# A new order for the first batch of a decoder layer: score products, key scores, values and transposes

## What was changed

The first batch's order is written anew on all four engines. The query score products go through both token tiles of a head pair before the next pair (`i % 2`), and wait for the keys of their pair and the queries of their half instead of for all. The products of the third and fourth similarities move from ST0 to the four shared banks and later in time. Key scores of the first batch begin among the weight transposes; the value projection follows the scales; the output of the gates moves behind the projection. The last peak of the keys is read from the bank, not from its copy. For batch 2 the keys' rounders come early, the queries' after the second norm. The filler products move partly to AV0.

```diff
@@ -198,6 +198,5 @@
         plan(("cq", 1), "SA0")
-        plan(("sim", 2), "ST0")
-        plan(("sim", 3), "ST0")
         early = [("xt", 0), ("xt", 1), ("qk", 0), ("qk", 1), ("xt", 2), ("xt", 3)]
-        early += [("qk", n) for n in range(2, 8)] + [("v", n) for n in range(4)] + [("wt", n) for n in range(NWG)]
+        early += [("qk", n) for n in range(2, 8)] + [("v", n) for n in range(4)]
+        early += [("wt", n) for n in (0, 1, 2, 3, 8, 9)] + [("sim", 2), ("sim", 3)] + [("wt", n) for n in (4, 5, 7, 6)]
         for n, key in enumerate(early):
@@ -284,2 +283,3 @@
         amax_done, gmax_done = sem("amax_done"), sem("gmax_done")
+        last_peak = sem("peak_of_last_keys_read")
         scales_done = sem("scales_done")
@@ -288,3 +288,3 @@
         quantized = [sem(f"quantized_{n}") for n in "qkv"]
-        km_done = [sem(f"kmask_half{u}_written") for u in range(2)]
+        km_done = [sem(f"kmask_pair{hp}_written") for hp in range(HG // 2)]
         q_staged, q_moved = sem("queries_staged"), sem("queries_moved")
@@ -353,3 +353,3 @@
                     sp.dma_start(kmask[HD * hh:HD * (hh + 1), b % 2, hh:NH:HG, :],
-                                 k8[HD * hh:HD * (hh + 1), :, :]).then_inc(km_done[hh // 4], 16)
+                                 k8[HD * hh:HD * (hh + 1), :, :]).then_inc(km_done[hh // 2], 16)
 
@@ -412,4 +412,4 @@
 
-                if kind < 2 and b >= 2:
-                    pool.wait_ge(both_rounders_done, b - 1)
+                if kind < 2 and b > 2:
+                    pool.wait_ge(both_rounders_done, b - 2)
                 else:
@@ -437,4 +437,4 @@
                 else:
-                    for u in range(2):
-                        pool.wait_ge(km_done[u], 16 * 4 * b)
+                    for hp in range(HG // 2):
+                        pool.wait_ge(km_done[hp], 16 * 2 * b)
                     dst = k8[:, :, :]
@@ -473,4 +473,5 @@
             on_grid(1, 1)
+            pool.wait_ge(rounders_done[0], 2)
+            on_grid(0, 2)
             on_grid(1, 0)
-            on_grid(0, 2)
 
@@ -482,3 +483,5 @@
                 pool.tensor_tensor(x_sb[:, t, :], x_sb[:, t, :], bout[:], ALU.add).then_inc(bias_added, 1)
+            pool.wait_ge(rounders_done[1], 3)
             on_grid(1, 2)
+            on_grid(2, 1)
             def low_weights(first, last):
@@ -493,3 +496,2 @@
                 if b == 0:
-                    on_grid(2, 1)
                     inv_std(0, 1)
@@ -576,3 +578,3 @@
 
-                act.wait_ge(scales_done, 2 if kind < 2 else 3)
+                act.wait_ge(scales_done, 1 if kind < 2 else 3)
                 if b >= 1:
@@ -682,2 +684,4 @@
             for n in range(2, 8):
+                if n == 7:
+                    act.wait_ge(last_peak, 1)
                 qk_out(n)
@@ -685,3 +689,2 @@
                     tanh_sim(0)
-            values_out(0)
             similarities(1)
@@ -690,17 +693,29 @@
             scale_qkv(0, 0)
-            for n in range(1, 4):
-                values_out(n)
+            values_out(0)
+            context_q(1)
+            weigh_sim(0)
+            values_out(1)
             scale_qkv(1, 1)
-            context_q(1)
+            values_out(2)
+            values_out(3)
+            weights_out(0)
+            scale_qkv(1, 0)
+            weights_out(1)
+            weights_out(2)
+            scale_qkv(0, 2)
+            weights_out(3)
+            weights_out(8)
+            weights_out(9)
+            maxima_out(0, 0)
+            exponentials(0, 0, 2)
+            weights_out(4)
+            exponentials(0, 2, 3)
             similarities(2)
-            scale_qkv(1, 0)
+            exponentials(0, 3, 4)
             similarities(3)
-            weigh_sim(0)
-            for n in range(6):
-                weights_out(n)
-            scale_qkv(0, 2)
-            for n in range(6, NWG):
-                weights_out(n)
-            maxima_out(0, 0)
-            exponentials(0, 0, 6)
+            exponentials(0, 4, 5)
+            weights_out(5)
+            weights_out(7)
+            exponentials(0, 5, 6)
+            weights_out(6)
             maxima_out(0, 1)
@@ -710,13 +725,11 @@
             weights_out(NWG + 1)
+            scale_qkv(1, 2)
             exponentials(0, 10, 12)
             weights_out(NWG + 2)
+            scale_qkv(2, 1)
             attended(0, 0)
-            exponentials(0, 12, 14)
-            weights_out(NWG + 3)
-            exponentials(0, 14, NH)
+            exponentials(0, 12, NH)
+            maxima_out(1, 0)
             weights_out(NWG + 4)
-            gates_out()
-            scale_qkv(1, 2)
             attended(0, 1)
-            maxima_out(1, 0)
             scale_wout()
@@ -726,5 +739,2 @@
 
-                if second:
-                    scale_qkv(b + 2, 1)
-                    scale_qkv(b + 2, 0)
                 if b == 0:
@@ -732,4 +742,7 @@
                     attention_across(0)
+                    weights_out(NWG + 3)
                     exponentials(1, 2, 4)
+                    scale_qkv(2, 0)
                     maxima_out(1, 1)
+                    gates_out()
                     exponentials(1, 4, 8)
@@ -749,2 +762,5 @@
                 else:
+                    if second:
+                        scale_qkv(b + 2, 1)
+                        scale_qkv(b + 2, 0)
                     if nxt:
@@ -894,3 +910,3 @@
                 for i in range(first, last):
-                    g, t, hp = i // (2 * HG // 2), (i // (HG // 2)) % 2, i % (HG // 2)
+                    g, t, hp = i // (2 * HG // 2), i % 2, i // 2 % (HG // 2)
                     h = g * HG + 2 * hp
@@ -1025,2 +1041,7 @@
                 hf, kind, g = n // 4, (n // 2) % 2, n % 2
+                if n == 7:
+                    src = full(dve, ("qk", n))
+                    dve.tensor_reduce(amax[:, kind, 2 * hf + g:2 * hf + g + 1], src[:, :], AX.X, ALU.max,
+                                      apply_absolute_value=True).then_inc(last_peak, 1)
+                    break
                 m = abs_max(kind, 2 * hf + g, ("qk", n), qkraw[:, kind, g, hf * 512:(hf + 1) * 512])
@@ -1031,2 +1052,3 @@
             after(m)
+            dve.wait_ge(last_peak, 1)
             dve.tensor_reduce(amax3[:, 0:2], amax[:, 0:2, :], AX.X, ALU.max).then_inc(amax_done, 1)
@@ -1036,3 +1058,2 @@
             dve.tensor_scalar(gdiag[:, :], ident[0:2, 0:2], gmax[:, 0:1], None, ALU.mult).then_inc(gmax_done, 1)
-            m = abs_max(2, 0, ("v", 0), vraw[:, 0:2, :].rearrange("p t c -> p (t c)"))
             src = full(dve, ("mx", 1))
@@ -1046,4 +1067,7 @@
             quantize_first()
+            m = abs_max(2, 0, ("v", 0), vraw[:, 0:2, :].rearrange("p t c -> p (t c)"))
             m = abs_max(2, 1, ("v", 1), vraw[:, 2:4, :].rearrange("p t c -> p (t c)"))
+            topk_rounds(0, 6, 7)
             m = abs_max(2, 2, ("v", 2), vraw[:, 4:6, :].rearrange("p t c -> p (t c)"))
+            row_maxima(0, 0, 1)
             m = abs_max(2, 3, ("v", 3), vraw[:, 6:8, :].rearrange("p t c -> p (t c)"))
@@ -1051,5 +1075,6 @@
             dve.tensor_reduce(amax3[:, 2:3], amax[:, 2, :], AX.X, ALU.max).then_inc(amax_done, 1)
+            row_maxima(0, 1, 2)
             src = full(dve, ("mx", 2))
             release(dve.tensor_reduce(gmaxv[:, :], src[0:1, 0:P], AX.X, ALU.max), ("mx", 2))
-            rounders(1, 1)
+            row_maxima(0, 2, 3)
             src = full(dve, ("mx", 3))
@@ -1058,22 +1083,20 @@
             dve.reciprocal(inv3[:, 2:3], scale3[:, 2:3]).then_inc(scales_done, 1)
-            topk_rounds(0, 6, 7)
-            row_maxima(0, 0, 1)
+            rounders(1, 1)
+            row_maxima(0, 3, 8)
+            split_maxima(0, 0)
+            rounders(0, 2)
             rounders(1, 0)
-            row_maxima(0, 1, 9)
-            split_maxima(0, 0)
-            row_maxima(0, 9, 12)
-            rounders(0, 2)
-            row_maxima(0, 12, NSF)
+            row_maxima(0, 8, NSF)
             split_maxima(0, 1)
+            topk_rounds(0, 7, 8)
             row_maxima(1, 0, 2)
-            topk_rounds(0, 7, 8)
-            row_maxima(1, 2, 5)
             topk_rounds(0, 8, 9)
-            row_maxima(1, 5, 9)
+            row_maxima(1, 2, 4)
+            topk_rounds(0, 9, ROUNDS)
+            row_maxima(1, 4, 8)
             split_maxima(1, 0)
-            row_maxima(1, 9, 11)
-            topk_rounds(0, 9, ROUNDS)
             adjacency(0)
             rounders(1, 2)
-            row_maxima(1, 11, 13)
+            rounders(2, 1)
+            row_maxima(1, 8, 12)
 
@@ -1086,5 +1109,4 @@
                     heads_out(0)
-                    row_maxima(1, 13, NSF)
+                    row_maxima(1, 12, NSF)
                     split_maxima(1, 1)
-                    rounders_of_queries_and_keys(2)
                     residual1(0)
@@ -1093,2 +1115,3 @@
                     norm2(0)
+                    rounders(2, 0)
                     topk_rounds(1, 0, 2)
@@ -1123,3 +1146,3 @@
                 if b == 0:
```

(121 more changed lines are left out.)

## The computation

```python
q8, q_scale = act_quant(q)      # scale = max|q| / 448 over all batches; rounded to float8_e4m3
k8, k_scale = act_quant(k)
scores = einsum('bhqd,bhkd->bhqk', q8, k8) * (q_scale * k_scale) / sqrt(hd)      # 16 heads of 16
attn = softmax(scores)
out = einsum('bhqk,bhkd->bhqd', attn, v8) * v_scale       # then @ W_out + b_out
x = layernorm(x + out)
sim = ...                       # ctx_512: similarity of all pairs of tokens, 256 x 256
mask = sim >= (76th largest of its row)
A = sigmoid(sim) * mask; A = (A + A.T) / 2
x = layernorm(x + (1 - gamma) * x + gamma * A)
x = layernorm(x + experts(x))   # 8 experts, top 2 of them, and a shared one of 256
```

## Where the time went without the edit

| | |
|---|---|
| three runs, median (lowest to highest) | 237.45 us (236.42 to 237.47) |
| the profiled execution | 237.15 us, span 235.3 us |
| TensorE busy | 216.1 us, 92% |
| VectorE busy | 183.9 us, 78% |
| ScalarE busy | 119.0 us, 51% |
| GpSimd busy | 94.6 us, 40% |
| granted TensorE clock | 0.999 |

### One profiled run, no edit

The page is one execution under the profiler, slowest core; times in us unless marked ns, Lnnn a source line. Parts: engine busy times, 40 slices in busy tenths (PEclk is TensorE's granted clock), DMA queues, the critical chain, the costliest instruction groups (busy, mean ns, idle before and its releaser), DMA issues.

```text
span 235.3 us, 4072 instructions
## 1 busy us (share of the span) xinstructions
PE 216.1 (92%) x1380; PEld 157.7 (67%) x1380; DVE 183.9 (78%) x568; ACT 119.0 (51%) x211; POOL 94.6 (40%) x99
## 2 busy tenths in 40 slices
PE   7999997879989899799899999998998999999991
PEld 2554765736555568567656777875566999889980
DVE  6299689999989869999999889988965878562123
ACT  2444465789896871118965644667734411224100
POOL 8400037649045540432441526268292245122621
PEclk9999999999999999999999999999999999999999
DMA  4799100000000016000001060000000600006001
GB/s 136 248 356 307 62 8 14 24 0 3 0 3 5 19 29 202 0 0 3 1 24 28 0 221 29 0 1 0 3 0 20 207 22 1 3 24 223 4 0 45
DMA packets 12207, 13.39 MB, mean 57 GB/s; under 512 B 2445, under 2 KB 11418, under 8 KB 11674
## 3 DMA queue, kind: packets, MB, share of 16 engines
q1 hardware_dynamic: 12186, 13.13, 18.0%
HBM read 11.18 MB, written 1.09 MB: 52 GB/s over the span
## 4 chain that ended last, share of the span: by engine, by line
PE 45%; DVE 5%; ACT 4%; issue 3%; POOLq 0%; POOL 0%; ACTq 0%; DVEq 0%
PE MU L1319 11%; PE MG L1319 9%; PE MU L1332 4%; PE MG L1332 4%; PE AV L1276 3%; PE SA L1332 3%; PE ST L1261 3%; ACT wgu_expo_silu L636 2%; PE AV L1301 2%; PE SA L1242 2%; PE AV L1158 2%; DVE negm L898 2%; PE SA L1158 1%; PE AV L1352 1%; DVE work L823 1%
## 5 line engine op out<-in xcount | busy, mean ns | idle before, releaser
L470 POOL TENSOR_TENSOR wd_hid<-hid,cb 128x512 f32<-128x512 f32 x20 | 25.7, 1301 | 46.4 <-DMA cb<-comb_dram 25.2
L636 ACT ACTIVATE wgu_expo_silu<-ST,cexp 128x512 f32<-128x512 f32 x64 | 40.3, 687 | 8.0 <-PE ST L1261 8.0
L898 DVE TENSOR_REDUCE negm<-SA 128x2 f32<-128x512 f32 x64 | 41.0, 682 | 1.6 <-PE SA L1242 1.2
L664 ACT ACTIVATE wgu_expo_silu<-MG 128x512 f32<-128x512 f32 x20 | 12.0, 598 | 45.4 <-PE MG L1319 45.4
L417 POOL TENSOR_TENSOR qs<-qs,qm 128x512 f32<-128x512 f32 x11 | 14.0, 1272 | 48.7 <-DVE qm L869 39.5
L976 DVE TENSOR_TENSOR hid<-MU,wgu_expo_silu 128x512 f32<-128x512 f32 x20 | 13.8, 690 | 17.6 <-PE MU L1319 15.3
L1261 PE MATMUL ST<-qx,kmask 128*128 128x256 bf16 x128 | 23.0, 274 | 4.7 <-ACT wgu_expo_silu L636 2.8
L818 DVE MAX8 top<-work 128x8 f32<-128x256 f32 x72 | 26.7, 413 | 0.0
L823 DVE MATCH_REPLACE8 work<-top,work 128x256 f32<-128x256 f32 x64 | 25.7, 408 | 0.0
L447 POOL TENSOR_TENSOR rstd<-vare,halfneg 128x2 f32<-128x2 f32 (+1 forms) x16 | 10.2, 639 | 37.6 <-DVE vare L923 37.5
L1242 PE MATMUL SA<-kmask,qx 128*128 128x512 bf16 x64 | 21.9, 381 | 3.4 <-DVE negm L898 3.4
(11 more groups left out here) (212 smaller groups left out, 477.2 us busy)
## 6 DMA issues: line engine op xcount, KB each, us to landing
cb<-comb_dram SPq DMA_DIRECT2D x4, 1152.0 KB, 5.7
x_sb<-in_x_dram SPq DMA_DIRECT2D x2, 512.0 KB, 4.8
wgu_expo_silu<-in_L_ffn_w_gate_dram SPq DMA_DIRECT2D x1, 1024.0 KB, 8.7
wgu_expo_silu<-in_L_ffn_w_up_dram SPq DMA_DIRECT2D x1, 1024.0 KB, 8.7
wd_hid<-in_L_ffn_w_down_dram SPq DMA_DIRECT2D x2, 512.0 KB, 6.4
out_dram<-yo SPq DMA_DIRECT2D x8, 128.0 KB, 1.7
wqkv_avT_attn<-in_L_attn_W_qkv_dram SPq DMA_DIRECT2D x1, 512.0 KB, 5.1
kmask<-k SPq DMA_DIRECT2D x32, 16.0 KB, 1.8
```

Of the source, the lines that this page charges most:

```text
L470: pool.tensor_tensor(hid[:, 2 * f:2 * f + 2, :], hid1[:, n % RING, :, :], weight, ALU.mult).then_inc(hid_done, 1)
L636: release(act.activation(expo[:, h % ER, :, :], src[:, :].rearrange("p (t s) -> p t s", t=QT), ACT.Exp, scale=cexp[:, 0:1]), ("st", b, h))
L898: release(dve.tensor_reduce(negm[:, t, h:h + 2], src[:, :].rearrange("p (h s) -> p h s", h=2), AX.X, ALU.max, negate=True), ("s", b, i))
```

## Expected

VectorE was taken to set the pace where the change acts, busy 47.57 of 53 us from 26 to 79 us. Gains of 0.9 + 0.5 + 1.0 + 1.0 = 3.4 us off 237.45 gave 234.0 us, between 231.8 and 236.8.

## Timing with the edit

The kernel now needs 0.95% more time.

The changed kernel takes 239.52 us (median of 6 runs, 239.06 to 239.94) against 237.38 us (6 runs, 236.42 to 237.5): a ratio of 1.0095, 95% interval 1.0073 to 1.0116. It is slower by 2.1 us. The profiled execution took 239.08 us, with a span of 237.3 us and a granted clock of 0.995 of the full 2.4 GHz.

The account below looks back on a forecast made before the run.

Parts of the forecast that it names:

- An earlier start, 0.9 us: Before the first rounded keys: last peak read from its bank, 0.6 us; scaling not waiting for the exponent's factor, 0.3 us.
- Less VectorE work ahead of the second norm, 0.5 us: Between last row maximum and first residual: batch 2's joint rounders leave, only the keys' half returns earlier; net 0.5 us.
- 1.0 us of idle time filled ahead of the norm: VectorE, 26 to 79 us, 5.4 us idle: finer key-score waits and spread exponentials fill 1.0 us.
- 1.0 us filled after the norm: Top-k fills a 1.43 us gap, TensorE's 1.21 us wait mostly goes, queries' rounders return 0.86 us; net 1.0 us.
- Nothing changes from the last expert pair on: From 104 us on TensorE is full and nothing changes, so all 3.4 us gained reaches the end.
- The rival, 239 us: ScalarE, 26 to 79 us: scalings waiting for GpSimd precede exponentials, heads no earlier than 66.15; 239 us; slower had chance 0.07.
- The rival's other claim: After the second norm: the first hidden product comes later behind three top-k rounds; part of the 239 us, slower 0.07.

## Review

### Why the prediction was wrong

**The main cause.** The forecast was 3.4 us less than before, 234.0 us; the changed kernel takes 2.1 us more, 239.52 us. The new order places the second batch's first two score products on TensorE behind the first batch's key scores 6 and 7, the value products of heads 0 to 3 and a weight transpose. VectorE, whose row maxima need those products, stands idle for 2.87 us, from 52.98 to 55.85 us, and hands the loss on to the first heads and the second norm. With these two products alone moved ahead of key score 6, the changed kernel took 236.86 us in place of 239.52; with them ahead of the value products only, 236.63 us; and the kernel before took 239.38 us, in place of 236.75 beside it, with these two products put as late as in the change and the third moved behind them. So the displacement costs 2.4 to 2.7 us (the first by the stretch between the last maxima and the first heads, the second by the medians), and without it the change as a whole would be 0.2% faster to no different (ratios 0.9983 and 0.9995 to the kernel before, the intervals of both reaching past 1). That turns the sign of the result, but it is about half of the 5.5 us between forecast and measurement. Most of the other half is a second loss in the same stretch, 2.47 us, whose cause stays open (below).

The prediction's steps, one by one:

- **An earlier start, 0.9 us: right in its two terms, and one was left out.** Reading the last peak of the keys from its bank brought 0.62 us, and not waiting for the exponent's factor 0.30. The stretch from the peaks to the first rounded keys shortened by 1.51 us (8.29 to 6.78): another 0.68 us came between two small operations of VectorE that bring the scale (1.36 us apart before, 0.68 after), where the peak of the first value projection (0.69 us at 27.32) no longer stands and the projection itself comes later on TensorE, and 0.09 us were lost in between. The forecast had no term for that. The start put into the old order by itself brought 0.6 us (236.68 against 237.32), as 1.11 us were lost again before the first batch's maxima were done.
- **Less VectorE work ahead of the second norm, 0.5 us: right.** From the first heads to the norm's end the changed kernel takes 12.32 us for 12.83.
- **1.0 us of idle time filled ahead of the norm: this step failed.** The argument was that finer waits let the row maxima begin sooner and that the exponentials are spread among weight copies; the sum had no term for a new wait. The first batch's maxima did come sooner, by 1.9 us (50.14 against 52.04). But from there to the first heads (the transposes of the first batch's attended values) the time grew from 14.11 to 18.99 us, by 4.88 us. The prediction read the budget of VectorE from its busy and idle time, as if TensorE would have the next score product ready. It did not follow TensorE's list from the moment at which the last maximum is taken: what stands ahead of the next score product there, and what does each wait for?
- **1.0 us filled after the norm: half right.** TensorE's wait for maxima at the fourth expert pair went from 1.21 to 0.15 us as forecast. The stretch from the norm to the last expert pair shortened by 0.53 us only (24.92 to 24.39). TensorE, behind with key scores and filler products, came to the crossing of the tokens at 82.08 us, 0.63 us after the norm's end at 81.45; before the change it was waiting there and began within 0.06 us.
- **Nothing changes from the last expert pair on: right.** Its gate product starts 1.94 us later, and the spans differ by 2.0 us.
- **The rival, 239 us: the right side, and mostly the wrong reason.** It had the heads held back by scalings on ScalarE that wait for GpSimd. ScalarE starts the two scalings of that stretch without a wait, and the heads came 2.8 us earlier (66.32 for 69.13 us, of which 0.4 us lie ahead of the stretch) with ScalarE's order untouched and two score products moved. With these scalings behind the first copy of value products and the copy of maxima behind both, the kernel took 241.52 us, 2 us more: VectorE then waited 1.45 us for a scaling that its own order wants early. The rival's other claim came true: the first hidden product started 10.46 us after the norm's end, behind three top-k rounds, in place of 8.28. It did not reach TensorE as a wait.

The sum as measured, first peaks to last expert pair: -1.51 - 0.51 + 4.88 - 0.51 - 0.53 = +1.82 us; the other 0.12 us lie ahead of it. Of the 4.88 us, 2.41 went when the two products were moved. The other 2.47 us were not isolated. VectorE's timeline shows where they lie: with the two products first, it waits four times (0.44, 0.66, 0.61 and 0.35 us) in place of once (0.51), does the keys' rounders of batch 2 (0.85 us) ahead of the heads, and its first split of maxima takes 1.16 us in place of 0.19, against one row maximum (0.64 us) less and 0.23 us less for the first two maxima of the second batch (1.28 for 1.51). These add up to 2.50 us. Which of them the heads would come sooner without is an argument, not a test.

The Trainium skill, in "TensorE: Matmul & The Clock Gate", Part 3, "The mechanism", says that matmuls are "strict FIFO, no reordering". The trace agrees: the score products' banks were empty from 50.14 us, and they started at 55.43, after two earlier groups of matmuls had waited 0.58 and 0.84 us for ScalarE.

### What to carry to other kernels

An engine that is 90% busy is fed by others: before its work is reordered, find on the feeding engine's list the next item it needs at the moment when it runs dry, and add up the waits of everything ahead of that item. A product that the busiest engine needs may have to stand ahead of products that wait for a third engine; here that place was worth 2.4 to 2.7 us, while all the other parts of a large change came to 0.1 to 0.5 us together, which is not clear of none. A gain that starts early shows at the end only if every later handover keeps it (here 1.5 us at the start became 0.6): compare the lengths between a few fixed events, not the times at which they happen.

### What the runs showed of the hardware

A cast of 16 elements on VectorE that takes 0.17 to 0.19 us elsewhere took 1.16 us in the changed kernel, with nothing to wait for. GpSimd's timeline in the same stretch:

```profile
48.68 2.62 POOL L428 TENSOR_TENSOR qx<-qs,qm 64x512 bf16<-64x512 f32 x2
52.08 1.41 POOL L483 TENSOR_TENSOR x_sb<-x_sb,bout 128x256 f32<-128x256 f32 x2 [0.78 <-PE AV L1274]
```

The cast begins at 50.17, while GpSimd's second subtraction runs, and ends at 51.33, just after that one's end at 51.30. In the kernel before, the same cast ran beside the end of a GpSimd operation:

```profile
50.96 1.27 POOL L442 TENSOR_TENSOR v<-qs,qm 128x512 f32<-128x512 f32 x1
```

That one ended at 52.23, and the cast ran from 52.08 to 52.27. It is the same in all eight traces: the cast takes 1.16 or 1.17 us in the five kernels with the new order and 0.18 or 0.19 in the three with the old one, and each time it ends 0.03 to 0.05 us behind GpSimd's operation. The row maxima, which VectorE reads from a bank, ran at 0.68 us beside GpSimd's work all the same. The Trainium skill, in "SBUF — State Buffer", Terms, describes a port pair that VectorE and GpSimd share, held for a full instruction, with the other engine fully blocked meanwhile; the cast that ends 0.03 us behind GpSimd's operation agrees with that. No run here moved GpSimd's work to test it.
